# A vision-token block on one core: the first two normalizations by logarithm, exponential and a Newton step, and a second pair of PSUM banks from the sixth expert

### Which function is being tuned?

```python
h = tok(x, W)                              # (4, 1024, 64): patches, rfft, linear
h = concat([cls_tok, h], axis=1)           # 1025 tokens
n1 = (h - mean) / sqrt(var + 1e-5)         # first normalization, over 64 channels
k = exp(clip(xk @ Wk, -60, 30)); v = xv @ Wv; r = xr @ Wr   # xk, xv, xr: n1 mixed with n1 of the token before
h = h + (sigmoid(r) * (Wdecay @ (k * v)) / cumsum(k)) @ Wo
n2 = (h - mean) / sqrt(var + 1e-5)         # second normalization
logits = n2 @ gate_w + gate_b; top-2, softmax
moe = sum_2 w * (relu(n2 @ w1 + b1) @ w2 + b2)
h = h + ((n2 + moe - mean) / sqrt(var + 1e-5)) * gamma + beta
```

### Which lines change?

The power on GpSimd is left out for the first and second normalizations. Instead ScalarE takes the logarithm of var + eps and the exponential of minus a half of it, and VectorE refines the result by one Newton step of three instructions (`refine`). The copy that spreads the first factor over 64 columns becomes a step of its own, SP. The second pair of banks is used from pass 5 on instead of 10. The list of steps is arranged anew. The last normalization and the class token's keep the power on GpSimd.

The diff, without a tile of constants, the tables of steps by name and some counts of a semaphore:

```diff
@@ -43,28 +43,28 @@
 BANK_Y, PAIR_A, PAIR_Z = 4, 0, 6
 
 FILL = (
-    ("E", 0), ("E", 1), ("E", 2), ("E", 3), ("E", 4), ("P", 0), ("C", "x"), ("E", 5), ("P2", 0), ("E", 6),
-    ("E", 7), ("H", 0), ("E", 8), ("C", "rot"), ("V1", 0), ("C", "kv"), ("E", 9), ("W2", 0), ("GR", 0), ("H", 1),
-    ("E", 10), ("E", 11), ("E", 12), ("E", 13), ("C", "c0"), ("BC", 0), ("C", "att"), ("C", "norm"), ("C", "C0"),
-    ("KV", 0), ("R", 0), ("V1", 1), ("KT", 0), ("E", 14), ("E", 15), ("H", 2), ("H", 3), ("Q", 0), ("Q2", 0),
-    ("W", 0), ("F", 0), ("BC", 1), ("AT", 0), ("S2", 0), ("KV", 1), ("R", 1), ("LG", 0), ("KT", 1), ("Q", 1),
-    ("WR", 0), ("V1", 2), ("LT", 0), ("V1", 3), ("G", 0), ("Q2", 1), ("W", 1), ("WR", 1), ("GT", 0), ("BC", 2),
-    ("BC", 3), ("AT", 1), ("S2", 1), ("KV", 2), ("X", 0), ("LG", 1), ("KT", 2), ("R", 2), ("I", 0), ("X", 1),
-    ("X", 2), ("F", 2),
+    ("E", 0), ("E", 1), ("E", 2), ("E", 3), ("P", 0), ("C", "x"), ("E", 4), ("E", 5), ("E", 6), ("GR", 0),
+    ("E", 7), ("E", 8), ("P2", 0), ("E", 9), ("H", 0), ("H", 1), ("C", "rot"), ("V1", 0), ("SP", 0), ("C", "kv"),
+    ("E", 10), ("E", 11), ("C", "c0"), ("BC", 0), ("C", "att"), ("C", "norm"), ("C", "C0"), ("V1", 1), ("SP", 1),
+    ("KV", 0), ("E", 12), ("BC", 1), ("KT", 0), ("W2", 0), ("E", 13), ("R", 0), ("Q", 0), ("E", 14), ("E", 15),
+    ("H", 2), ("F", 0), ("H", 3), ("Q2", 0), ("W", 0), ("KV", 1), ("AT", 0), ("V1", 2), ("R", 1), ("KT", 1),
+    ("Q", 1), ("S2", 0), ("SP", 2), ("LG", 0), ("WR", 0), ("BC", 2), ("LT", 0), ("G", 0), ("Q2", 1), ("W", 1),
+    ("WR", 1), ("GT", 0), ("KV", 2), ("V1", 3), ("SP", 3), ("AT", 1), ("KT", 2), ("R", 2), ("X", 0), ("BC", 3),
+    ("F", 2), ("S2", 1), ("I", 0), ("X", 1), ("Q", 2), ("KV", 3), ("X", 2), ("Q2", 2), ("W", 2),
 )
 
 BETWEEN = {
-    0: (("Q", 2),), 3: (("LT", 1), ("G", 1)), 4: (("KV", 3),), 5: (("Q2", 2), ("W", 2), ("GT", 1)), 6: (("R", 3),),
-    7: (("AT", 2), ("KT", 3)), 11: (("Q", 3), ("Q2", 3), ("S2", 2)), 12: (("LG", 2), ("LT", 2), ("W", 3)),
-    13: (("X2", 0),), 15: (("Y", 0), ("AT", 3)), 16: (("G", 2), ("S2", 3)), 18: (("LG", 3), ("GT", 2)),
-    21: (("LT", 3),), 22: (("G", 3),), 24: (("GT", 3),), 25: (("T", 0),), 31: (("U", 0), ("X2", 1)),
-    32: (("Y", 1), ("V", 0), ("T", 1)), 38: (("U", 1),), 40: (("V", 1), ("C", "turn")), 42: (("C", "turn2"),),
-    45: (("X2", 2),), 46: (("C", "gates"),), 47: (("C", "gates2"), ("C", "z"), ("Y", 2), ("C", "z2")),
-    51: (("C", "spread"), ("C", "h")), 57: (("C", "y"), ("C", "add")), 59: (("T", 2), ("C", "out")),
-    60: (("C", "out2"), ("U", 2)), 62: (("C", "out3"), ("V", 2), ("X2", 3)), 63: (("Y", 3), ("T", 3), ("U", 3)),
+    1: (("LG", 1),), 2: (("R", 3),), 3: (("LT", 1), ("G", 1)), 5: (("AT", 2), ("GT", 1)), 6: (("S2", 2),),
+    7: (("KT", 3), ("LG", 2), ("Q", 3), ("Q2", 3), ("W", 3)), 11: (("LT", 2),), 14: (("X2", 0),),
+    15: (("Y", 0), ("AT", 3), ("G", 2), ("S2", 3)), 16: (("LG", 3),), 19: (("LT", 3),), 21: (("G", 3),),
+    24: (("GT", 2), ("GT", 3)), 25: (("T", 0),), 31: (("U", 0), ("X2", 1), ("Y", 1)), 33: (("V", 0), ("T", 1)),
+    35: (("U", 1), ("V", 1)), 38: (("C", "turn"),), 39: (("C", "turn2"),),
+    41: (("C", "gates"), ("C", "gates2"), ("C", "z"), ("C", "z2")), 42: (("C", "spread"),), 46: (("X2", 2),),
+    47: (("C", "h"), ("C", "y"), ("Y", 2)), 49: (("C", "add"),), 51: (("T", 2),), 57: (("U", 2), ("V", 2)),
+    60: (("C", "out"), ("C", "out2"), ("C", "out3")), 63: (("X2", 3), ("Y", 3), ("T", 3), ("U", 3)),
 }
 
-TWO_FROM = 10
+TWO_FROM = 5
 NORM_LATE = 4
 PARTS = (0, 1, 2, 4, 7, 11, 17)
 
@@ -709,7 +710,13 @@
                 fn(sq[:, k % 2, :], h[:, k, :], ACT.Square).then_inc(sq_ok, 1)
 
             def var1(k):
-                act.wait_ge(r1_ok, k + 1)
+                act.wait_ge(v1_ps, k + 1)
+                fn(st1[:, k % 2, 0, :], ps[:, norm_bank(k), 0:NG], ACT.Ln, bias=epsc[:, 0:1]).then_inc(v1_ok, 1)
+                act.wait_ge(v1_ok, 2 * k + 1)
+                fn(st1[:, k % 2, 1, :], st1[:, k % 2, 0, :], ACT.Exp, scale=-0.5).then_inc(v1_ok, 1)
+
+            def spread1(k):
+                act.wait_ge(r1_ok, 3 * k + 3)
                 fn(rx[:, k % 2, :, :], st1[:, k % 2, 1, :].unsqueeze(2).broadcast_to([P, NG, D]),
                    ACT.Copy).then_inc(rx_ok, 1)
 
@@ -730,6 +737,13 @@
                     act.wait_ge(lg_ps, k - 1)
                 fn(sq2[:, k % 2, :], h[:, k, :], ACT.Square).then_inc(sq2_ok, 1)
                 fn(h1b[:, k, :], h[:, k, :], ACT.Identity, bias=bcol[:, 0:1])
+
+            def logits(k):
+                act.wait_ge(lg_ps, k + 1)
+                fn(st2[:, k % 2, :, :], ps[:, bank_of(k), P:P + NG].rearrange("p (i g) -> p g i", g=2), ACT.Ln,
+                   bias=epsc[:, 0:1]).then_inc(v2_ok, 1)
+                act.wait_ge(v2_ok, 2 * k + 1)
+                fn(rstd2(k), st2[:, k % 2, :, :], ACT.Exp, scale=-0.5).then_inc(v2_ok, 1)
 
             def gates(k):
                 act.wait_ge(gap_ok, k + 1)
@@ -880,9 +895,17 @@
                     dve.tensor_copy(h[D:P, k, :].rearrange("p (v n) -> p n v", n=NPATCH),
                                     ps[at:at + D, embed_bank(k // 2) + 1, :].rearrange("p (n v) -> p n v", v=UV)).then_inc(hb_ok, 1)
 
+            def refine(var, root, work, done, base):
+
+                stt(work, var, EPS, root, ALU.add, ALU.mult).then_inc(done, 1)
+                dve.wait_ge(done, base + 1)
+                stt(work, work, -0.5, root, ALU.mult, ALU.mult).then_inc(done, 1)
+                dve.wait_ge(done, base + 2)
+                stt(root, work, 1.5, root, ALU.add, ALU.mult).then_inc(done, 1)
+
             def var1(k):
-                dve.wait_ge(v1_ps, k + 1)
-                ts(st1[:, k % 2, 0, :], ps[:, norm_bank(k), 0:NG], EPS, None, ALU.add).then_inc(v1_ok, 1)
+                dve.wait_ge(v1_ok, 2 * k + 2)
+                refine(ps[:, norm_bank(k), 0:NG], st1[:, k % 2, 1, :], st1[:, k % 2, 0, :], r1_ok, 3 * k)
 
             def scale1(k):
                 dve.wait_ge(bc_ps, k + 1)
@@ -940,9 +963,9 @@
                 tt(h[:, k, :], ps[:, bank_of(k), :], h[:, k, :], ALU.add).then_inc(h1_ok, 1)
 
             def logits(k):
-                dve.wait_ge(lg_ps, k + 1)
-                ts(st2[:, k % 2, :, :], ps[:, bank_of(k), P:P + NG].rearrange("p (i g) -> p g i", g=2), EPS, None,
-                   ALU.add).then_inc(v2_ok, 1)
+                dve.wait_ge(v2_ok, 2 * k + 2)
+                refine(ps[:, bank_of(k), P:P + NG].rearrange("p (i g) -> p g i", g=2), rstd2(k), st2[:, k % 2, :, :],
+                       r2_ok, 3 * k)
 
             def far_sums(k):
                 dve.wait_ge(far_ps, k // 2 + 1)
@@ -952,13 +975,14 @@
 
             def choose(k):
                 rstd = rstd2(k).unsqueeze(3).broadcast_to([P, 2, NT, NE])
-                dve.wait_ge(r2_ok, k + 1)
+                dve.wait_ge(r2_ok, 3 * k + 3)
                 if k == 0:
-                    dve.wait_ge(set_up, 2)
+                    dve.wait_ge(set_up, 3)
                 tt(lg[:, :, :].rearrange("p (g i) e -> p g i e", g=2),
                    ps[:, bank_of(k), 0:P].rearrange("p (g i e) -> p g i e", g=2, e=NE), rstd, ALU.mult).then_inc(lg_ok, 1)
-                tt(gwt[:, k % 2, 2 * P:].rearrange("p (g w i) -> p w g i", g=2, w=2)[:, 1, :, :], st2[:, k % 2, :, :],
-                   rstd2(k), ALU.mult).then_inc(std_ok, 1)
+                stt(gwt[:, k % 2, 2 * P:].rearrange("p (g w i) -> p w g i", g=2, w=2)[:, 1, :, :],
+                    ps[:, bank_of(k), P:P + NG].rearrange("p (i g) -> p g i", g=2), EPS, rstd2(k), ALU.add,
+                    ALU.mult).then_inc(std_ok, 1)
                 dve.wait_ge(lg_ok, 2 * k + 1)
                 tt(lg[:, :, :], lg[:, :, :], gbb.unsqueeze(1).broadcast_to([P, NG, NE]), ALU.add).then_inc(lg_ok, 1)
                 dve.wait_ge(lg_ok, 2 * k + 2)
@@ -1174,15 +1198,6 @@
 
         @block.gpsimd
         def _(pool):
-            def var1(k):
-                pool.wait_ge(v1_ok, k + 1)
-                pool.tensor_tensor(st1[:, k % 2, 1, :], st1[:, k % 2, 0, :], mhalf[:, :], ALU.pow).then_inc(r1_ok, 1)
-
-            def logits(k):
-                pool.wait_ge(v2_ok, k + 1)
-                pool.tensor_tensor(rstd2(k), st2[:, k % 2, :, :], mhalf[:, :].rearrange("p (g i) -> p g i", g=2),
-                                   ALU.pow).then_inc(r2_ok, 1)
-
             def norm_out(k):
                 for part, cols in enumerate(final_parts(k)):
                     i0, i1 = cols.start // D, cols.stop // D
...
```

More of the change, by code:

```diff
@@ L134, in build @@
         mhalf = sb("mhalf", [P, NG])
+        epsc = sb("epsc", [P, 1])
         rot = sb("rot", [P, D])
@@ L822, in cls @@
                     ln_square(2, y3cl[:, 1:2, :], y3cl[:, 2:3, :])
+            act.wait_ge(set_up, 3)
             act.wait_ge(fold_ps, 1)
@@ L828, in _ @@
                 fn(dst, src, ACT.Copy).then_inc(wfa_ok, 1)
-            steps = {"H": take_h, "V1": var1, "KV": kv, "R": r, "S2": square2, "LT": gates, "GT": turn_gates, "I": relu,
```

(6 more changed lines are left out.)

### What did one profiled run look like?

How to read it: one execution, slowest core, us unless ns; L and a number is a source line. 1 busy time by engine, 2 the same in 40 slices (tenths; PEclk the granted TensorE clock), 3 DMA queues, 4 the chain that set the end, 5 groups by cost and what they waited for, 6 DMA issues and landing times.

```text
span 230.9 us, 5598 instructions
## 1 busy us (share of the span) xinstructions
PE 219.0 (95%) x2317; PEld 118.9 (51%) x2317; DVE 137.6 (60%) x387; ACT 100.8 (44%) x146; POOL 32.8 (14%) x55
## 2 busy tenths in 40 slices
PE   8799999999978989999999999999999999999992
PEld 7676797777647424443643533434343345333551
DVE  0870255684996797847596476456564374344483
ACT  2001332477143533456435556653655553554450
POOL 5050020300530200000200120302320000000323
PEclk9999999999999999999999999999999999999998
DMA  7999920000002999229990019994299930000022
GB/s 261 411 407 419 408 92 4 0 0 3 3 0 81 241 223 207 45 80 236 237 221 18 0 61 226 238 216 94 91 239 228 214 70 3 1 0 3 3 46 48
DMA packets 10378, 31.04 MB, mean 134 GB/s; under 512 B 5512, under 2 KB 6120, under 8 KB 8688
## 3 DMA queue, kind: packets, MB, share of 16 engines
q1 hardware_dynamic: 10284, 30.64, 48.2%
q10 hardware_dynamic: 68, 0.03, 0.1%
HBM read 29.28 MB, written 1.34 MB: 133 GB/s over the span
## 4 chain that ended last, share of the span: by engine, by line
PE 83%; DVE 6%; DMA 4%; issue 2%; ACT 2%; POOL 0%; POOLq 0%; SPq 0%; DVEq 0%; ACTq 0%
PE ps L535 24%; PE ps L547 22%; PE ps L369 12%; DMA big<-in_x 4%; PE ps L461 4%; PE ps L419 3%; PE ps L469 2%; PE ps L475 2%; PE ps L437 2%; PE ps L479 2%; PE ps L563 1%; ACT w1raw L755 1%; PE ps L584 1%; PE ps L512 1%; PE ps L446 1%
## 5 line engine op out<-in xcount | busy, mean ns | idle before, releaser
L755 ACT ACTIVATE w1raw<-ps 128x1024 f32<-128x1024 f32 (+1 forms) x65 | 65.6, 1010 | 51.4 <-PE ps L535 51.3
L535 PE MATMUL ps<-xg,w1r 64*64 64x512 f32 (+1 forms) x520 | 67.8, 592 | 1.3 <-ACT w1raw L755 1.3
L547 PE MATMUL ps<-w1raw,w2r 64*64 64x512 f32 (+1 forms) x520 | 66.4, 582 | 0.0
L1003 DVE TENSOR_TENSOR xg<-h,big 128x512 f32<-128x512 f32 x64 | 44.9, 715 | 26.5 <-PE ps L535 24.6
L547 PEld LDWEIGHTS ps<-w1raw,w2r 64*64 64x64 f32 x520 | 19.8, 132 | 32.7 <-issue 18.4
L535 PEld LDWEIGHTS ps<-xg,w1r 64*64 64x64 f32 x520 | 17.7, 132 | 29.6 <-issue 24.1
L369 PE MATMUL ps<-big,wf 64*64 64x256 f32 (+1 forms) x512 | 27.9, 371 | 1.7 <-DMA big<-in_x 1.7
L369 PEld LDWEIGHTS ps<-big,wf 64*64 64x64 f32 x512 | 21.4, 133 | 6.6 <-DMA big<-in_x 1.9
L1183 POOL TENSOR_TENSOR gwt<-st,mhalf 128x8 f32<-128x8 f32 x4 | 6.9, 1731 | 74.5 <-DVE st L944 74.5
L1190 POOL TENSOR_TENSOR st<-st,mhalf 128x8 f32<-128x8 f32 (+1 forms) x5 | 7.7, 1536 | 69.2 <-DVE st L1022 64.6
L461 PE MATMUL ps<-G,kvs 128*128 128x512 f32 (+3 forms) x48 | 14.0, 441 | 0.0
(11 more groups left out here) (235 smaller groups left out, 227.2 us busy)
## 6 DMA issues: line engine op xcount, KB each, us to landing
big<-gate_rows SPq DMA_DIRECT2D x8, 768.0 KB, 14.8
big<-in_x SPq DMA_DIRECT2D x2, 2304.0 KB, 14.9
big<-gate_rows SPq DMA_DIRECT2D x8, 512.0 KB, 9.8
big<-in_x SPq DMA_DIRECT2D x2, 1792.0 KB, 19.6
big<-gate_rows SPq DMA_DIRECT2D x8, 384.0 KB, 6.5
big<-gate_rows SPq DMA_DIRECT2D x16, 128.0 KB, 2.8
big<-gate_rows SPq DMA_DIRECT2D x8, 256.0 KB, 4.2
w1raw<-in_w SPq DMA_DIRECT2D x1, 1024.0 KB, 26.6
```

The costliest lines, as they stand in the source:

```text
L535: last = mm(ps[cols, pair + g, t], w1r[rows, e, cols], xg[rows, n % 3, t], start=True, stop=True)
L547: last = mm(ps[D * g:D * g + D, BANK_Y + f, t], w2r[rows, e, :], hr[rows, n % 2, g, t], start=False, stop=e == NE - 1, skip_group_check=True)
L755: fn(hr[:, n % 2, :, t], ps[:, pair:pair + 2, t], ACT.Relu).then_inc(relu_ok, 1)
L1003: tt(xg[:, n % 3, :], h[:, k, :], gbs[:, k % 2, e, :], ALU.mult).then_inc(xg_ok, 1)
```

### How long did it take before?

| what | value |
|---|---|
| time, median of 3 runs | 234.17 us (232.86 to 234.29) |
| the profiled execution | 232.7 us, its span 230.9 us |
| TensorE (PE) busy | 219.0 us, 95% of the span |
| VectorE (DVE) busy | 137.6 us, 60% |
| ScalarE (ACT) busy | 100.8 us, 44% |
| GpSimd (POOL) busy | 32.8 us, 14% |
| chain that ended last | PE 83%, DVE 6%, DMA 4%, issue 2%, ACT 2% |

### What was predicted before the run?

TensorE was taken to bound the kernel, so only its idle time could be won: about 1 us of relu waits plus about 1.3 us from the new order, 2.3 us off 234.17 us, giving 231.9 us, range 229.8 to 235.0 us.

### What happened to the run time?

The edit cost 3.0% of the run time.

The changed kernel takes 240.54 us (240.32 to 240.75, 4 runs), the kernel before 233.51 us beside it: the ratio is 1.0302, with a 95% interval of 1.0254 to 1.0351. It is slower by 3%, outside the range, and on the side that the prediction's rival with the two function tables stood for. The profiled execution has a span of 238.6 us; before it was 230.9 us. The runs of the kernel before lie near 232.7 us or near 234.2 us, with a median of 232.72 us over the 19 runs beside most of the experiments: against that the changed kernel is 3.4% slower.

The account below looks back on a forecast made before the run.

Parts of the forecast that it names:

- rival with the two function tables: ScalarE, each factor: without a shared table, two loads of 1.28 us, up to 20 us; about 237 us; slower by over 1%: 0.18.
- the table loads at nothing: ScalarE's logarithm and exponential: the 2.3 us sum had no load term; the skill names one set holding both functions.
- the case with the loads: ScalarE: two loads of 1.28 us per factor, factors later than before, a few delays meeting PE; about 237 us.
- the new order and the earlier second pair of banks: PE's idle time: order recovers about 1.3 of 2.0 us at 58.1 to 70.0 us; earlier pair saves about 1 us.
- the factor coming sooner: Each of eight factors, without GpSimd's 1.65 us power, comes about 0.9 us sooner; GpSimd's relief by itself is worth nothing.
- The worry that VectorE gets more work: VectorE, which holds PE up from 58.1 to 70.0 us, gets some 0.3 us more work per tile.
- PE bounds the kernel and its real matmuls don't change: TensorE: busy for 219.0 of 230.9 us with unchanged matmuls, so only its idle time can be won back.
- The waits for the relu of the pass before: PE, 78.8 to 92.2 us: three waits of an expert's first matmul, 1.3 us; earlier second pair saves about 1 us.
- estimates of 0.2 and 0.16 us: Each factor gains two ScalarE instructions of about 0.2 us each and three VectorE ones of 0.16 us, like the add's.

### Why was the prediction wrong?

**The main cause.** The measured outcome, 240.54 us and 3% slower, comes from function table loads on ScalarE. The kernel loads one table before the change and 17 after it: in the order of its instructions each logarithm and each exponential behind it got a load of its own, so each of the eight factors paid two loads of 1.283 us, 20.5 us in all. For the first factor, the steps from the variance to the spreading copy took 2.00 us before (28.63 to 30.63 us) and 3.71 us with the loads (29.67 to 33.38 us). With one table loaded by hand that holds both functions, a single line added, the kernel took 230.74 us instead of 240.54 us, 1.1% faster than the kernel before instead of 3.0% slower.

**The step that failed: the table loads at nothing.** The prediction named two loads per factor as the way to the other side, priced them at 1.28 us each from the one load of the trace before, and gave that case about 237 us; its sum of 231.9 us had no term for them, and it gave only 0.18 to a time slower by over 1%. So it took it that one table would be loaded for both functions, for which the trace before had no evidence: its single load served no logarithm. That term measured 9.8 us (240.54 against 230.74 us). The Trainium skill ("ScalarE: Activation LUTs", section on table sets) names a set that holds exp and ln and counts one load for ln followed by exp. The run with the load by hand agrees: its trace has a single load, which serves all functions of this kernel; the changed kernel's trace differs, with 16 loads for eight such pairs, and the measurement decides: that a set exists doesn't mean that it is the one loaded.

**The price of the case with the loads, about 237 us, was 3.5 us too low.** ScalarE takes its steps in order, so the loads delayed more than the factors. The squares of the first tile's second normalization stood behind two loads of the third tile's factor; four loads lay on 9.5 us of the chain that ran through ScalarE alone, and ten on the chain up to 80 us. Measured against the kernel with one table, by the start of the same steps in the two chains and timelines, the changed kernel was 1.4 us late at the end of the embedding (49.25 against 47.86 us), 4.7 us at the first tile's gates (71.28 against 66.56 us) and 8.0 us at the first tile's expert bias (91.08 against 83.11 us); the 9.7 us at the end (spans of 238.6 and 228.9 us) had been reached by the third tile's bias (166.83 against 157.10 us). Part of this is PE's clock: PE stood idle for 2.0 and 2.5 us, and after each of these waits the granted clock was 0.50, the 1.2 GHz level, for some microseconds. With useless matmuls in these two waits and all loads kept, no stretch there was at half clock and the kernel took 238.09 us, 2.5 us less. The remaining 7.3 us are the delay itself, and that is on the low side: the kernel with one table had a fall of the clock of its own in the run behind its trace, and its four runs with a mean granted clock of 0.994 took 229.18 to 229.42 us; against these the delay alone is nearer 8.8 us (238.09 us at 0.995).

**The rest of the sum.** Without the extra loads the change gains 2.0 us (230.74 against 232.72 us) where 2.3 us were forecast. The size was near, but the account of it was not. The prediction gave all of it to the new order and the earlier second pair of banks, and nothing to the factor coming sooner. With the order and the pair changed and the power on GpSimd kept, the ratio was 0.997 (0.9943 to 0.9998), some 0.7 us; the other 0.8% came only with the new factor. The clock blurs this split: the one run of the new order with a mean clock of 0.998 took 230.91 us, 1.8 us less than before, and the other nine, at 0.972 to 0.986, took longer. How much of the forecast the order would be worth at full clock thus stays open. And the new factor alone is no gain: in the old order, with one table, it made the kernel 2.1% slower. There its Newton step stood inside the first tile's gates on VectorE and held them up by 1 us more than the add had done; this is read from the timelines, and how much of the loss it is, beside PE's clock at half from about 71 to 79 us there, was not tried. The worry that VectorE gets more work was right in kind, though its 0.3 us is for one factor and so 0.6 us for a tile with its two; what seems to matter is where in VectorE's order that work stands.

**What held.** PE bounds the kernel and its real matmuls don't change: with the waits filled it is busy for 223.2 us, of which the two rows of fillers take 1.81 and 2.27 us, so 219.1 us are left, as before. The waits for the relu of the pass before (1.3 us) did go with the new order and the earlier second pair, and stayed in the old order with the old pair. Without loads the first factor took 1.14 us from the logarithm to the spreading copy (30.25 to 31.39 us), 0.86 us less than by the power, near the 0.9 us forecast. The two ScalarE instructions cost 0.27 and 0.21 us and each Newton instruction takes 0.17 us, near the estimates of 0.2 and 0.16 us.

### What carries over to other kernels?

Before a function is added to ScalarE, find out which table it will be loaded from next to its neighbours, not whether a common table exists; a pair of functions in turn can cost 2.6 us a time, and one load by hand turned a loss of 3% into a gain of 1%. Price a delay on an engine that works in order by everything that stands behind it there, and try to move a waiting step out of the middle of a chain that another engine needs. Where TensorE is the bound, look at the granted clock behind each wait such as the two here (2.0 and 2.5 us). Where it falls, the wait counts twice, once as idle time and once for the clock after it, but only if nothing else decides the end of the stretch at half clock.

### What was not expected of the hardware?

A fall of the clock is not always paid for. The granted clock was at half for some 10.2 us in the changed kernel (reckoned from 1 us windows between 62 and 67 and between 79 and 87 us), but only the second stretch moved the end, by 2.6 us; the first lay under a chain of ScalarE's and VectorE's that ended at 71.3 us either way. And in the kernel with one table PE's longest wait in that part was 0.8 us, and still the clock was at 0.50 from 76 to 79 us, while a wait of 1.5 us in the kernel before, up to 69.86 us, and one of 0.75 us in the changed kernel, up to 71.28 us, left it at 1.00 in the microseconds behind them. What set the fall off was not tried.
